# Block start times, norm chain, memsets and weight split moved in a one-core ViT tower kernel

## What was changed

Slots are program positions, not times. The eight halves of block 0 take one slot each, from slot -25 on, where they took every second slot from -38 on. The first seven blocks start 8, 6, 5, 4, 3, 2 and 1 slots later against their attention, with their halves spread evenly up to the next block's start, and the six stages of their norm chain stand in consecutive slots instead of over eight. The head matrices, the A matrices and the loads of the large weights take new places in the lead-in (-14, -9 and -16). The fp16 split of the large weights moves from slot -14 to slot 20. VectorE's memsets come first in its program, and GpSimd waits for them in front of its first split and not in front of its first halving.

```diff
--- before.py
+++ after.py
@@ -57,7 +57,9 @@
 FC2_SLOTS = (46, 48, 54, 56)
 V_SLOT, AV_SLOT = 5, 8
 G_LEAD = 3
-HEADS_SLOT, A_SLOT, WEIGHTS_SLOT = -30, -23, -14
+HEADS_SLOT, A_SLOT, LOAD_SLOT, WEIGHTS_SLOT = -14, -9, -16, 20
+LATER = (8, 6, 5, 4, 3, 2, 1)
+SHORT_CHAIN = (0, 1, 2, 3, 4, 5)
 FC1_BANK = (0, 1, 0, 0, 1, 0)
 BIG = 2.0 ** 60
 
@@ -71,7 +73,14 @@
     return SLOTS * b // NBLK
 
 
-FIRST_SLOT, LAST_SLOT = HALVE, first_slot(NBLK) + FC2_SLOTS[-1] + 3
+START = [first_slot(b) + HALVE + (LATER[b] if b < len(LATER) else 0) for b in range(NBLK + 1)]
+HALF_SLOTS = [START[1] - HPB + i for i in range(HPB)] + [START[b] + i * (START[b + 1] - START[b]) // HPB
+                                                         for b in range(1, NBLK) for i in range(HPB)]
+HALF_AT = {s: n for n, s in enumerate(HALF_SLOTS)}
+CHAIN = ("u", "ut", "w", "var", "pn", "pt")
+CHAIN_AT = [{first_slot(b) + (U_SLOT + LATER[b] + SHORT_CHAIN[k] if b < len(LATER) else offset): b for b in range(NBLK)}
+            for k, offset in enumerate((U_SLOT, UT_SLOT, W_SLOT, VAR_SLOT, PN_SLOT, PT_SLOT))]
+FIRST_SLOT, LAST_SLOT = HALF_SLOTS[0], first_slot(NBLK) + FC2_SLOTS[-1] + 3
 BLOCK_AT = {first_slot(b): b for b in range(NBLK)}
 NEXT_AT = {first_slot(b + 1): b for b in range(NBLK)}
 
@@ -98,10 +107,14 @@
     return None
 
 
-def half_at(s, offset):
-
-    found = block_in(s, range(offset, offset + 2 * HPB, 2))
-    return None if found is None else found[0] * HPB + found[1]
+def chain_at(s, stage):
+
+    return CHAIN_AT[CHAIN.index(stage)].get(s)
+
+
+def half_at(s, late=0):
+
+    return HALF_AT.get(s - late)
 
 
 def image_at(s, offset):
@@ -153,9 +166,9 @@
 def m_turns(s):
 
     turns = []
-    for what, offset in (("ut", UT_SLOT), ("w", W_SLOT), ("pt", PT_SLOT)):
-        if block_at(s, offset) is not None:
-            turns.append((what, block_at(s, offset)))
+    for what in ("ut", "w", "pt"):
+        if chain_at(s, what) is not None:
+            turns.append((what, chain_at(s, what)))
     for what, offsets in (("h2", H2_SLOTS), ("xt", XT_SLOTS)):
         found = block_in(s, offsets)
         if found is not None:
@@ -376,7 +389,7 @@
         ATTN = 6
         CONSTS = 5
         WEIGHTS = 9
-        HEADS_DONE, A_DONE = 19, 25
+        HEADS_DONE, A_DONE = 20, 26
 
         block = ctx.enter_context(nc.Block())
 
@@ -421,10 +434,10 @@
                     sp.dma_start(dst, src).then_inc(cls_w_in, 16)
 
             for s in range(FIRST_SLOT, LAST_SLOT):
-                n = half_at(s, SUM)
+                n = half_at(s, SUM - HALVE)
                 if n is not None and n + RING < NHALF:
                     load_x(n + RING)
-                if s == HEADS_SLOT:
+                if s == LOAD_SLOT:
                     load_weights()
                 blk = fc2_at(s, 2)
                 if blk is not None and blk[1] == NT - 1:
@@ -466,6 +479,8 @@
             def u_split(b):
 
                 sums = pooled[:, b % 2, :, :].unsqueeze(2).broadcast_to([TP, NT, 2, NCH])
+                if b == 0:
+                    pool.wait_ge(memory_set, 2)
                 pool.wait_ge(x_pooled, HPB * (b + 1))
                 wait(pool, ut_full, b)
                 p.tensor_copy(u_tok[:, :, 0:4:2, 0:NCH], sums).then_inc(u_hi_set, 1)
@@ -513,18 +528,17 @@
                 p.tensor_tensor(hid[:, b % 2, 1, m, :], gelu32[:, n % GELU_RING, :], hid[:, b % 2, 0, m, :],
                                 ALU.subtract).then_inc(hid_set, 1)
 
-            pool.wait_ge(memory_set, 2)
             for s in range(FIRST_SLOT, LAST_SLOT):
                 chunk = block_in(s - 5, FC1_SLOTS)
                 if chunk is not None:
                     hid_low(MT * chunk[0] + chunk[1])
-                if block_at(s, U_SLOT) is not None:
-                    u_split(block_at(s, U_SLOT))
-                if block_at(s, PN_SLOT) is not None:
-                    normal_p(block_at(s, PN_SLOT))
+                if chain_at(s, "u") is not None:
+                    u_split(chain_at(s, "u"))
+                if chain_at(s, "pn") is not None:
+                    normal_p(chain_at(s, "pn"))
                 if block_at(s, STAT2_SLOT) is not None:
                     normal_h(block_at(s, STAT2_SLOT))
-                n = half_at(s, HALVE)
+                n = half_at(s)
                 if n is not None:
                     halve(n)
 
@@ -579,13 +593,13 @@
                     copy_v(image_at(s, V_SLOT + 1))
                 if image_at(s, AV_SLOT + 1) is not None:
                     copy_y_hi(image_at(s, AV_SLOT + 1))
-                b = block_at(s, UT_SLOT)
+                b = chain_at(s, "ut")
                 if b is not None:
                     act.wait_ge(ut_full, b + 1)
                     wait(act, h2_full, 2 * (b - UBLK + 1))
                     c = b % UBLK * BT
                     a.activation(u_stack[0:64, c:c + BT], m_ps16[0:64, 0:BT], ACT.Copy).then_inc(u_stack_set, 1)
-                b = block_at(s, PT_SLOT)
+                b = chain_at(s, "pt")
                 if b is not None:
                     act.wait_ge(pt_full, b + 1)
 
@@ -909,31 +923,12 @@
                 dve.wait_ge(setup_v, count[0])
 
             v = nc.vector
-            dve.wait_ge(attn_in, 16 * ATTN)
-            step(v.tensor_reduce(c_sum[:, 0:1], c_raw[:, :], AX.X, ALU.add))
-            step(v.tensor_scalar(c_sum[:, 1:2], c_sum[:, 0:1], -1.0 / EMB, None, ALU.mult))
-            step(v.tensor_scalar(c_cen[:, :], c_raw[:, :], c_sum[:, 1:2], None, ALU.add))
-            dve.wait_ge(setup_p, 1)
-
-            def split_rows(dst, src, tmp):
-
-                step(v.tensor_copy(tmp, src))
-                step(v.tensor_copy(dst[0:32, :], src[0:32, :]))
-                step(v.tensor_tensor(dst[32:64, :], src[32:64, :], tmp[32:64, :], ALU.subtract))
-
-            split_rows(c_stack[:, :], g_ps[0:64, 0:EMB], setup16[:, 0:EMB])
-            step(v.tensor_copy(cct[:, 0, :], s_ps[0][:, 0:64]))
-            step(v.tensor_copy(cct[0:64, 1, :], s_ps[0][0:64, 64:128]))
-            dve.wait_ge(const_in, 16 * CONSTS)
             v.memset(u_tok[:, :, :, :], 0.0)
             v.memset(u_stack[64:128, :], 0.0)
             for stack in (c_stack, gram_stack, a_stack, mv_stack):
                 v.memset(stack[64:128, :], 0.0)
             v.memset(p_stack[64:128, 0, :], 0.0)
             v.memset(p_stack[0:64, 1, :], 0.0)
-
-            v.tensor_copy(mask_k1[:, :].rearrange("p (h t) -> p h t", h=4),
-                          mask_k0[0:K1, 0:K1].unsqueeze(1).broadcast_to([K1, 4, K1]))
             v.memset(p_tok[:, :, :, :], 0.0).then_inc(memory_set, 1)
             dve.wait_ge(memory_set, 1)
             v.memset(p_tok[:, :, 0:8:2, NCH:NCH + 1], 1.0)
@@ -942,6 +937,25 @@
             v.memset(half_c[:, :], 0.5)
             v.memset(minus_half[:, :], -0.5).then_inc(memory_set, 1)
             dve.wait_ge(memory_set, 2)
+
+            dve.wait_ge(attn_in, 16 * ATTN)
+            step(v.tensor_reduce(c_sum[:, 0:1], c_raw[:, :], AX.X, ALU.add))
+            step(v.tensor_scalar(c_sum[:, 1:2], c_sum[:, 0:1], -1.0 / EMB, None, ALU.mult))
+            step(v.tensor_scalar(c_cen[:, :], c_raw[:, :], c_sum[:, 1:2], None, ALU.add))
+            dve.wait_ge(setup_p, 1)
+
+            def split_rows(dst, src, tmp):
+
+                step(v.tensor_copy(tmp, src))
+                step(v.tensor_copy(dst[0:32, :], src[0:32, :]))
+                step(v.tensor_tensor(dst[32:64, :], src[32:64, :], tmp[32:64, :], ALU.subtract))
+
+            split_rows(c_stack[:, :], g_ps[0:64, 0:EMB], setup16[:, 0:EMB])
+            step(v.tensor_copy(cct[:, 0, :], s_ps[0][:, 0:64]))
+            step(v.tensor_copy(cct[0:64, 1, :], s_ps[0][0:64, 64:128]))
+            dve.wait_ge(const_in, 16 * CONSTS)
+            step(v.tensor_copy(mask_k1[:, :].rearrange("p (h t) -> p h t", h=4),
+                               mask_k0[0:K1, 0:K1].unsqueeze(1).broadcast_to([K1, 4, K1])))
 
             def heads_view(ps, c, n):
                 return ps[0:HD, c:c + 64 * n].rearrange("p (h c) -> p h c", h=n)
@@ -1074,8 +1088,8 @@
                 u = g_at(s, G_LEAD - 2)
                 if u is not None:
                     split_g(u)
-                if block_at(s, VAR_SLOT) is not None:
-                    square_sums(block_at(s, VAR_SLOT))
+                if chain_at(s, "var") is not None:
+                    square_sums(chain_at(s, "var"))
                 found = block_in(s - 1, H2_SLOTS)
                 if found is not None:
                     h2_stats(2 * found[0] + found[1])
```

More of the change, by code:

```diff
@@ L911, in _ @@
             v = nc.vector
+            v.memset(u_tok[:, :, :, :], 0.0)
+            v.memset(u_stack[64:128, :], 0.0)
+            for stack in (c_stack, gram_stack, a_stack, mv_stack):
+                v.memset(stack[64:128, :], 0.0)
+            v.memset(p_stack[64:128, 0, :], 0.0)
+            v.memset(p_stack[0:64, 1, :], 0.0)
+            v.memset(p_tok[:, :, :, :], 0.0).then_inc(memory_set, 1)
+            dve.wait_ge(memory_set, 1)
```

(6 more changed lines are left out.)

## The computation

```python
h = tok(x)                       # x (128,12,224,224): sums over 16x16 patches, 12 -> 192 features, 196 tokens per image
h = h + attn(layernorm(h))       # 12 heads of 16; relu(q k^T / 4) under a causal mask, times v
h = h + ffn(layernorm(h))        # fc1 192->768, gelu, fc2 768->192 for all tokens;
                                 # the first 6 tokens of an image get routed expert outputs instead
return h

pooled = x.reshape(B, C, n, 16, n, 16).sum(axis=(3, 5))
h = einsum('bcij,ce->bije', pooled, channel_weights)
```

## The kernel as it stood

| quantity | value |
|---|---|
| median of 3 runs | 1538.01 us (1536.15 to 1539.61) |
| profiled execution: its own time, its span | 1536.91 us, 1535.1 us |
| TensorE busy | 1379.2 us, 90% |
| VectorE busy | 1354.2 us, 88% |
| GpSimd busy | 1263.9 us, 82% |
| ScalarE busy | 933.5 us, 61% |
| halving on GpSimd (L463) | 392 times, mean 1816 ns; idle before it 33.0 us, of it 19.2 us for VectorE's last memset (L943) |
| patch sums on VectorE (L1022) | 392 times, mean 939 ns |

### Profiler output for the unedited kernel

The page is one execution under the profiler, slowest core; times in us unless marked ns, Lnnn a source line. Parts: engine busy times, 40 slices in busy tenths (PEclk is TensorE's granted clock), DMA queues, the critical chain, the costliest instruction groups (busy, mean ns, idle before and its releaser), DMA issues.

```text
span 1535.1 us, 47862 instructions
## 1 busy us (share of the span) xinstructions
PE 1379.2 (90%) x17854; PEld 1050.4 (68%) x17854; DVE 1354.2 (88%) x2849; ACT 933.5 (61%) x1976; POOL 1263.9 (82%) x1230
## 2 busy tenths in 40 slices
PE   7167999899999998999999999999999999999988
PEld 2145677777776777777777777777777767777667
DVE  2889999999999999999999999999999999987242
ACT  0135766667666666766666766667566665676531
POOL 4677998989999998999998999999999998863410
PEclk9988999999999999999999999999999999999999
DMA  7687777777777877777777777787787877760010
GB/s 253 256 289 253 233 252 237 242 243 241 242 263 228 258 235 247 249 247 262 236 241 232 249 251 250 238 262 239 231 260 241 266 234 229 244 177 28 25 49 16
DMA packets 89883, 342.62 MB, mean 223 GB/s; under 512 B 9897, under 2 KB 37559, under 8 KB 89336
## 3 DMA queue, kind: packets, MB, share of 16 engines
q1 hardware_dynamic: 89656, 339.56, 68.4%
HBM read 318.48 MB, written 19.86 MB: 220 GB/s over the span
## 4 chain that ended last, share of the span: by engine, by line
PE 49%; DVE 29%; issue 13%; ACT 6%; DMA 1%; POOL 1%; DVEq 0%; SPq 0%; ACTq 0%; POOLq 0%
PE f_ps L652 24%; PE y_ps L652 10%; DVE st L996 7%; DVE pooled L1022 6%; PE s_ps L652 6%; DVE g_stack L990 5%; PE g_ps L652 3%; DVE st L1002 3%; DVE y_t L1012 2%; PE k_ps L652 2%; DVE bn L1040 2%; ACT gelu L550 1%; PE m_ps L652 1%; ACT p_stack L596 1%; ACT hid L551 1%
## 5 line engine op out<-in xcount | busy, mean ns | idle before, releaser
L463 POOL TENSOR_TENSOR x_ring<-x_ring 128x768 f32<-128x768 f32 x392 | 707.1, 1816 | 33.0 <-DVE minus_half L943 19.2
L996 DVE SCALAR_TENSOR_TENSOR st<-s_ps,mask_k 128x392 f32<-128x392 f32 x768 | 424.3, 553 | 21.7 <-PE s_ps L652 20.8
L513 POOL TENSOR_TENSOR hid<-gelu,hid 128x512 f16<-128x512 f32 x294 | 339.7, 1160 | 51.1 <-ACT hid L551 50.5
L1022 DVE TENSOR_REDUCE pooled<-x_ring 128x6 f32<-128x768 f32 x392 | 367.4, 939 | 6.6 <-POOL x_ring L463 6.5
L542 ACT ACTIVATE g_hi<-g_ps 128x392 f16<-128x392 f32 x384 | 191.2, 498 | 235.9 <-PE g_ps L652 235.0
L652 PE MATMUL f_ps<-w_hi,hid 128*128 128x192 f16 x2352 | 322.7, 246 | 0.0
L652 PE MATMUL f_ps<-w_lo,hid 128*128 128x192 f16 x1176 | 289.3, 246 | 0.0
L652 PE MATMUL s_ps<-g_stack,p_stack 128*128 128x196 f16 x1536 | 255.2, 251 | 15.6 <-DVE st L996 14.8
L990 DVE SCALAR_TENSOR_TENSOR g_stack<-g_hi,neg_lo,g_ps 128x392 f16<-128x392 f16 x384 | 234.2, 610 | 15.9 <-ACT g_hi L542 15.7
L652 PE MATMUL f_ps<-x_hi,w_hi 128*128 128x512 f16 x588 | 224.0, 381 | 2.1 <-ACT hid L551 2.0
L652 PE MATMUL f_ps<-x_hi,w_lo 128*128 128x512 f16 x588 | 223.3, 380 | 0.0
(11 more groups left out here) (171 smaller groups left out, 2053.4 us busy)
## 6 DMA issues: line engine op xcount, KB each, us to landing
x_ring<-in_x SPq DMA_DIRECT2D x392, 768.0 KB, 5.0
out<-o_tok SPq DMA_DIRECT2D x49, 384.0 KB, 5.9
x_ring<-in_a_in_t SPq DMA_DIRECT2D x2, 1440.0 KB, 12.7
cx<-xhat SPq DMA_DIRECT2D x124, 4.5 KB
ch<-h_tok SPq DMA_DIRECT2D x124, 4.5 KB
a_out_early<-in_a_out_t SPq DMA_DIRECT2D x1, 1440.0 KB, 19.0
a_out_late<-in_a_out_t SPq DMA_DIRECT2D x1, 1440.0 KB, 20.6
y_t<-in_gate SPq DMA_DIRECT2D x1, 1152.0 KB, 6.1
```

The source lines that it names most:

```text
L463: p.tensor_tensor(w[:, :, 0:PIX // 2], w[:, :, 0:PIX // 2], w[:, :, PIX // 2:PIX], ALU.add).then_inc(x_halved, 1)
L513: p.tensor_tensor(hid[:, b % 2, 1, m, :], gelu32[:, n % GELU_RING, :], hid[:, b % 2, 0, m, :], ALU.subtract).then_inc(hid_set, 1)
L996: v.scalar_tensor_tensor(st0[:, s % S0_RING, :], s_ps[s % 2][:, 0:2 * TOK], 0.0, mask_k0[:, :], ALU.max, ALU.mult).then_inc(relu0_set, 1)
L1022: v.tensor_reduce(pooled[:, b % 2, i // 2, c:c + HCH], w[:, :, 0:PIX // 2], AX.X, ALU.add).then_inc(x_pooled, 1)
```

## Measured

Run time stayed within half a per cent, down by 0.47%.

The changed kernel takes 1530.13 us (median of 5 runs, 1529.39 to 1533.31) against 1538.01 us. The ratio is 0.9953 with a 95% interval of 0.9938 to 0.9968, so 4.9 to 9.5 us are gained. Its profiled execution took 1529.39 us with a span of 1527.6 us.

The account below looks back on a forecast made before the run. The prediction took VectorE to bound the kernel once the slots run: first ReLU -20.3, split +10.8, two later sums +1.8, chain stalls +2.2, together -5.5 us, giving 1532.5 us, range 1525 to 1540 us.

Parts of the forecast that it names:

- the direction and range: Whole kernel: faster by over 0.2% (chance 0.70), at 1525 to 1540 us.
- the sum: Whole kernel: -20.3 + 10.8 + 1.8 + 2.2 = -5.5 us, which gives 1532.5 us.
- VectorE sets the pace: Once the slots run: VectorE busy for 48.1 of 50 us between 100 and 150 us, TensorE for 35.6.
- Head products and A matrices stay at 48.4 us: Lead-in: the head products keep their place, so VectorE still finishes the A matrices at 48.4 us.
- the first ReLU comes at about 56.3 us: End of the lead-in: first ReLU 20.3 us earlier than the 76.6 us of before.
- The power chain of block 0 and the two halvings behind it: Lead-in after 48.4 us: power chain about 2.5 us, then two halvings of 1.81 us and their sums before the first ReLU.
- The split gives back 10.8 us: Weight split, moved into the slots where VectorE is the limit: costs 10.8 us there.
- Two later sums: Around slot 0: sixteen sums instead of eighteen precede it, so two more come after it, 1.8 us.
- the stalls of the short chains: Norm chains in consecutive slots: TensorE sometimes stands and VectorE behind it, 2.2 us over six blocks.
- The strongest way to the other side: Six short chains and TensorE's pause cost 2 us or more each, some 14 us, giving about 1544 us; slower: chance 0.10.
- the pause of TensorE during the split: Weight split inside the slots: TensorE's pause costs 2 us or more, in the case that ends at about 1544 us.

## Afterwards

### Why the direction and range were right, and which step of the sum failed

The main cause of the measured gain is the pooling plan: the first seven blocks pooled closer to their attention, in a shorter lead-in, so that VectorE idles less up to its first ReLU. With the memsets, the split and the even spread put back, it still gains 0.32% (ratio 0.9968, 0.9956 to 0.9980), about 4.9 us of the 7 to 8 us. In its trace VectorE has all eight sums of block 0 done while it waits for the head products, where the kernel before has three; in front of the first ReLU it idles 23.6 us in place of 33.2 us, and behind it, up to slot 140, 16.8 us in place of 12.2 us. Which part of the plan counts most (the places of block 0 and the head products, the later starts, the short chains) was not tried. The rest of the gain, 0.18% or 2.8 us (ratio 0.9982, 0.9974 to 0.9991), comes from a part that the prediction did not mention.

1. *VectorE sets the pace, and the time of the first ReLU plus what is put off decides.* This held. The kernel with the split put back into the lead-in had its first ReLU 8.3 us later and ended at the same ratio, 0.9954 against 0.9953. The split took 11.8 us there in place of 7.3 us, and up to slot 140 VectorE idled 5.3 us less: what counts is its work plus the idle time that its work does not cover.

2. *Head products and A matrices stay at 48.4 us, and the first ReLU comes at about 56.3 us.* Measured 48.6 and 57.6 us, so 19.0 us earlier where 20.3 were forecast. The power chain of block 0 and the two halvings behind it were the right list; VectorE waited 2.9 us for the first of the two.

3. *The split gives back 10.8 us.* It gave back 6.9 us of lead. The term was taken from a place where GpSimd was at work beside it. At slot 20 GpSimd stood still, as its program waited for the squares of block 2 that VectorE had yet to make behind the split (13.6 us in the timeline), and the same instructions took 7.3 us.

4. *Two later sums and the stalls of the short chains give back 1.8 + 2.2 us.* This step failed, in a count and in size. The sum counted 18 sums in front of slot 0, but a 19th stood in slot 0 itself, ahead of its ReLU, so with 19 before and 16 now three sums (2.8 us) were put off, and the squares of block 1 (0.4 us) with them. And the stalls were more. Besides the split, 19.0 - 6.9 - 2.3 = 9.8 us of lead were gone at slot 110: 3.2 us in slots 0 to 19, 3.3 us between slots 36 and 40, where the first transposes of block 0 for fc1 meet the chain of block 3, and 3.3 us elsewhere. Less the work put off, some 6.6 us are stalls, three times the forecast. In slot 37 VectorE waited 2.6 us at one stroke: the last transpose of block 3's chain waited 1.2 us for GpSimd, and the first transpose of block 0 for fc1 waited 1.4 us for ScalarE to copy that one. With block 3 pooled one slot earlier 0.9 us of the 3.3 came back, and 1.5 us more in slots 6 to 19, for a ratio of 0.9931. What holds the rest of slots 36 to 40 is not settled. The granted clock there was 1.00 before and 0.67 after (0.64 with block 3 one slot earlier), and no run held it fixed.

5. *No term for the slots that run in step.* The sum had nothing for blocks 7 to 48, as if they were left alone. The new formula for the halves also changes the blocks that have 15 slots. In the kernel before, the ReLU of some slots in which VectorE had no sum waited for scores, and the next slot had a sum. Its timeline over one such pair of slots, 303 and 304 (the second begins with the x subtraction, L1054):

```profile
602.02 0.55 DVE L996 SCALAR_TENSOR_TENSOR st<-s_ps,mask_k 128x392 f32<-128x392 f32 x1
602.56 0.62 DVE L990 SCALAR_TENSOR_TENSOR g_stack<-g_hi,neg_lo,g_ps 128x392 f16<-128x392 f16 x1
603.87 0.56 DVE L996 SCALAR_TENSOR_TENSOR st<-s_ps,mask_k 128x392 f32<-128x392 f32 x1 [0.69 <-PE s_ps L652]
...
604.93 0.69 DVE L1054 TENSOR_TENSOR x_lo<-m_ps,x_hi 128x512 f16<-128x512 f32 x1
605.54 0.55 DVE L1012 TENSOR_TENSOR y_t<-y_ps,y_t 128x392 f16<-128x392 f32 x1
606.01 0.94 DVE L1022 TENSOR_REDUCE pooled<-x_ring 128x6 f32<-128x768 f32 x1
606.87 0.55 DVE L996 SCALAR_TENSOR_TENSOR st<-s_ps,mask_k 128x392 f32<-128x392 f32 x1
```

The same slots in the changed kernel:

```profile
597.68 0.55 DVE L1010 SCALAR_TENSOR_TENSOR st<-s_ps,mask_k 128x392 f32<-128x392 f32 x1
598.68 0.62 DVE L1004 SCALAR_TENSOR_TENSOR g_stack<-g_hi,neg_lo,g_ps 128x392 f16<-128x392 f16 x1 [0.44 <-ACT g_hi L556]
599.22 0.95 DVE L1036 TENSOR_REDUCE pooled<-x_ring 128x6 f32<-128x768 f32 x1
600.08 0.56 DVE L1010 SCALAR_TENSOR_TENSOR st<-s_ps,mask_k 128x392 f32<-128x392 f32 x1
...
600.90 0.68 DVE L1068 TENSOR_TENSOR x_lo<-m_ps,x_hi 128x512 f16<-128x512 f32 x1
601.50 0.55 DVE L1026 TENSOR_TENSOR y_t<-y_ps,y_t 128x392 f16<-128x392 f32 x1
601.97 0.55 DVE L1010 SCALAR_TENSOR_TENSOR st<-s_ps,mask_k 128x392 f32<-128x392 f32 x1
```

The sum moved from slot 304 to slot 303, into the time in which the ReLU waited 0.69 us. From the first ReLU shown to the last, the same work takes 4.85 us before (602.02 to 606.87) and 4.29 us after (597.68 to 601.97). Between slots 100 and 700 the trace of before has nine such waits, of 0.55 to 0.75 us, 5.9 us together. Each stands in a slot into which the new formula moves a sum from the slot behind it. All nine are there with the formula taken out of the changed kernel, and none is left in the two kernels that have it. Over the 13 later blocks of 15 slots 4.4 us went (350.06 to 345.62 us); with that one formula put into the kernel before the same 4.4 us went, and with it taken out of the changed kernel they came back. The blocks of 16 slots took back 0.7 to 1.1 us.

6. *The strongest way to the other side: 14 us of stalls in place of 2.2 us, from the six short chains and the pause of TensorE during the split.* The stalls came to about 6.6 us, and they did not turn the result: with the even spread taken out the kernel still gained 0.32%. The pause had no part in it. With the split back in the lead-in TensorE did not pause there, the clock behind slot 20 was higher (0.83 in place of 0.50 from 100 to 110 us), and the lead lost between slots 20 and 140 was the same 5.8 us.

So the forecast of -5.5 us was near the measured time by luck in its terms, which were off against each other. By the traces, up to the last ReLU: the first ReLU came 1.3 us less early than forecast, the split was priced 3.9 us too high, the work put off and the stalls 5.8 us too low, and a steady gain of 3.8 us (2.8 us by the times) was left out.

Two parts of the change were worth nothing that can be measured. With the memsets put back, so that halving starts 9.4 us later, the ratio is 0.9952: the early halvings only made VectorE wait longer for the head products, 10.8 in place of 3.1 us. Nor was the place of the split worth anything, as told under 1. Both hold within the intervals of the ratios, some 2 to 3 us.

### What to carry to other kernels

When a schedule is given by a formula, list which steps of the steady state it moves, and not only those that the change is named for: moving seven sums by one slot in 13 of 49 blocks was worth 2.8 us, over a third of the whole gain. Where one engine is busy almost without a break once the loop runs (VectorE for 1034.8 of 1080 us here), moving its set-up work into or out of the loop may bring nothing, as with the split here; what counts is the idle time that it covers. A start that is 19 us earlier is not a time that is 19 us shorter: read the lead slot by slot, as it shows where it is given back.

### What the runs showed of the hardware

The same VectorE instructions of the weight split took 7.3 us where GpSimd stood still and 10.8 to 13.4 us where it was at work. Kernel before, VectorE:

```profile
55.90 2.44 DVE L972 SCALAR_TENSOR_TENSOR w_lo<-hid,w_hi 128x768 f16<-128x768 f32 x1
...
63.35 1.84 DVE L983 SCALAR_TENSOR_TENSOR b_stack<-b_raw,b_tmp 1x192 f16<-1x192 f32 x1
```

Kernel before, GpSimd:

```profile
58.52 2.15 POOL L482 TENSOR_TENSOR rstd<-var,minus_half 128x4 f32<-128x4 f32 x1
...
63.16 3.69 POOL L463 TENSOR_TENSOR x_ring<-x_ring 128x768 f32<-128x768 f32 x2
```

Changed kernel, VectorE, with GpSimd idle from 85.7 to 99.3 us:

```profile
92.74 0.96 DVE L986 SCALAR_TENSOR_TENSOR w_lo<-hid,w_hi 128x768 f16<-128x768 f32 x1
...
98.22 0.35 DVE L997 SCALAR_TENSOR_TENSOR b_stack<-b_raw,b_tmp 1x192 f16<-1x192 f32 x1
```

An instruction on 192 elements of one row takes 0.35 us alone and 1.84 us when a halving of 1.8 us has just begun: it ends at 65.19 us, 0.2 us behind the end of that halving. GpSimd pays as well, with 2.15 us for a power that takes 1.04 us elsewhere.

The Trainium skill, on its page "SBUF — State Buffer" under "SBUF: two separate sides", says that VectorE and GpSimd share one pair of ports, that the pair is an exclusive lock held for a whole instruction, and that a VectorE instruction with two SBUF inputs contends for it with a GpSimd instruction that reads SBUF. The slow instruction above has two inputs in SBUF, and the halving beside it reads SBUF. The traces here agree: 0.35 us became 1.84 us, about the rest of the halving.
